# GpSimd's zero fills wait for the second half's normalised tokens, the second half of x goes first on its queue, and the engines' orders are planned anew

## The chip, the cores and the metric

The kernel runs on all 8 cores of one Trainium2 chip, each core on its own sequence of 512 tokens with 128 features. The metric is the device time of the slowest core in microseconds (us), as a median over runs; lower is better.

## The reference

Two blocks, one after the other. For x of 8 sequences x 512 tokens x 128 features, each block computes

```
xn = layernorm(x)
s  = attention(xn)          # 16 heads of 8; block 0: rotary embedding, causal; block 1: biases, a slope per head times distance
g  = silu(ffn(xn))          # block 0: the one expert of 8 with the highest gate score; block 1: two experts of 8, hidden 256
x  = x + s * g
```

All in float32. Each block needs the layer norm of its input, then queries and keys, then scores, their maxima, the softmax products, and beside that the gate and the experts.

## The kernel before, in words

**Tiles.** x is held as 128 partitions x 4 blocks of 128 features. The four blocks are treated as two halves of 256 tokens (`HALVES`, `blocks_of`). Half 0 of x is loaded by SyncE's queue (L673), which then loads the packs of weights and tables in the order qk, rope, rows, gatev, second, expert0 (L676). Half 1 of x is loaded by ScalarE's queue (L898), behind a small load of 4 x 512 numbers, `fixed` (L897).

**The start of block 0.** VectorE fills `warm_in`, `neg_half` and `max_part`, then goes through its planned order. For each half, step "ln" takes the statistics (L1092, L1096) and the variance (L1099); GpSimd raises it to the power -1/2 (L1258, `ln_rstd`); step "xn" on VectorE subtracts and scales, one instruction for each block of 128 tokens (L1106). TensorE transposes the two blocks (L739), ScalarE copies the result to `xnT` (L907), and TensorE makes the four projections of that half (L749): keys, keys with neighbours swapped, queries, queries swapped. VectorE multiplies them by cosine and sine (L1124) and adds (L1131), the sum is split in a high and a low part (L916, L1137), TensorE spreads these over the rows of each head with 0/1 matrices (L777, L778), and from copies of that the scores are multiplied (L794).

**The zero fills.** The key tile `k_heads` (4 groups of heads x 4 x 512 for each partition) must be zero outside a head's own rows. Steps "zero": ScalarE fills groups 0 and 1 with four copies of a zero tile (L959), GpSimd fills groups 2 and 3 with one memset of 128 x 2048 each (L1252). SyncE then stores the fixed rows (L690) over the zeros: once for group 0, once for groups 1 to 3, and waits for the fills of those groups ahead of each. Before its planned steps ScalarE copies the identity (L900), waits for the load `fixed` and casts it (L902).

**What sets the orders.** Every engine runs a list of steps, `ORDER`. A planner at the top of the file computes the five lists when the kernel is built: `work()` gives each step its time on its engine, what it needs, and a rank; `list_schedule()` simulates the engines and lets each take, of the steps that can start soonest, the one with the lowest rank. The ranks come from the table `RANK` (L134) less `RANK["path"]` times the length of the chain behind the step; the times at which loads are taken to land stand in `LOADED` (L122). Where TensorE is planned idle, "warm" steps fill it with products nobody reads (L742). The semaphores that steps wait on are worked out from the same lists, so another order changes what an engine does next, not what any step computes. In `work()` the zero fills of GpSimd need step "ln" of half 1 (L160); in the program they wait for nothing and start when GpSimd's list reaches them.

**The rest.** Score tiles go from TensorE (L794) to VectorE for the row maxima (L1180 in block 0, with the causal mask; L1183 in block 1), GpSimd splits the maxima (L1267, L1269), TensorE transposes them (L802), VectorE adds them to the queries (L1188), TensorE makes the scores again the other way round (L810), ScalarE takes the exponential (L983), GpSimd masks the diagonal tiles in block 0 (L1276), TensorE multiplies with the values (L828). The experts of block 0 are L1283 on GpSimd and L870 on TensorE, those of block 1 L884, L1010 and L893. At the end of block 0 a half goes through L845 (transposed attention output) and L854 (output weights), the sum with x, and then layer norm, projections and keys of block 1 for that half.

Of the kernel before, what the change touches and what calls it, by code (L numbers as in the profile page):

```python
# [50 lines left out]
def blocks_of(half):  # L51
    return slice(HALF * half, HALF * half + HALF)
# [58 lines left out]
def place(t, kb):  # L111
# [5 lines left out]
PE, ACT_E, DVE, POOL, SP, QUEUE = "tensor", "scalar", "vector", "gpsimd", "sync", "queue"  # L117
# [1 line left out]
SEEN = {PE: 0.05, ACT_E: 0.034, DVE: 0.034, POOL: 0.1, SP: 0.1}  # L119
OVERLAP = {PE: 0.0, ACT_E: 0.105, DVE: 0.084, POOL: 0.047, SP: 0.0}  # L120
SWITCH, RELOAD, DRAIN = 0.1, 0.105, 0.17
LOADED = {"x0": 3.9, "x1": 4.2, "qk": 5.2, "rope": 7.9, "rows": 9.0, "gatev": 10.3, "second": 12.0,   # L122
          "expert0": 14.0, "w1": 45.0, "w2": 50.0}
ACT_FROM = 4.0
XE_FROM = 0.475
XE_EVERY = 0.718
# [5 lines left out]
SLACK = {PE: 0.0, ACT_E: 0.0, DVE: 0.0, POOL: 0.083, SP: 0.0}  # L132
STICK = 0.3
RANK = {  # L134
# [5 lines left out]
    "hid": 170.98, "slopes": -19.0, "gating": (-143.79, 78.96), "tail": (81.34, 258.52), "reader": (-55.48, 81.62),  # L140
    "piece": -20.54, "kz": (32.15, 151.66), "fixed": -142.67, "half": 188.41, "path": 60.31, "near": 7.72,
    "near_each": -3.09, "later": -47.06, "zero": 76.38, "ones": (-217.71, 163.54),
}


def work():
# [4 lines left out]
    def add(step, rank, needs, *chain, reader=None):  # L151

        for n, (engine, us) in enumerate(chain):
            todo[step, engine] = us, list(needs), rank if n == 0 or reader is None else reader
            needs = [(step, engine)]

    add(("slopes", 1), RANK["slopes"], ["rows", (("s", 0, 0, 0, 0), DVE)], (DVE, 1.15))
    for g in range(GROUPS):
        for engine, step in zero_steps(g):
            add(step, RANK["zero"] + 2 * g + (step[3] or 0), [ACT_FROM] if engine == ACT_E else [(("ln", 0, 1), POOL)],  # L160
                (engine, 1.03 if engine == ACT_E else 1.85))
    for n, groups in enumerate(FIXED_FOR):
        add(("fixed", 0, n), RANK["fixed"] + n, [(step, engine) for g in groups for engine, step in zero_steps(g)], (SP, 0.75 * MEMBERS), (QUEUE, 2.3))
    for l in LAYERS:
# [7 lines left out]
        for t in HALVES:  # L172
            piece = RANK["piece"] * t if l else RANK["later"] * t
# [16 lines left out]
        for t in HALVES:  # L190
            piece = RANK["piece"] * t if l else RANK["half"] * t
# [26 lines left out]
            else:  # L218
                chunk = lambda n: (n // (E * NF), n // NF % E, n % NF)
                for n in range(E * NF):  # L220
                    at = E * NF * t + n
                    step, r = ("h", l, *chunk(at)), b + piece + RANK["h"][0] + RANK["h"][1] * n
# [12 lines left out]
        for t in HALVES:  # L235
            piece = RANK["piece"] * t if l else RANK["later"] * t
            for g in range(GROUPS):
                for n in "qk":
                    r = b + (piece + RANK["chain"][l] + 2 if g == 0 else MEMBERS * g + RANK["sel"][l] + (0 if l else piece))
                    reader, split = sel_reader(n, g), placed_at_once(l, n, g, t)  # L240
# [25 lines left out]
        for n, (t, g) in enumerate(sequence):  # L266
            pieces = key_pieces(l, t)
            rows = [(("fixed", 0, fixed_with(g)), QUEUE), (("sel", l, "q", g, t), sel_reader("q", g))] + [(("sel", l, "k", g, piece), ACT_E) if placed_at_once(l, "k", g, piece) else (("kz", l, piece), QUEUE)
                                                               for piece in pieces]
            base = b + MEMBERS * n  # L270
            for m in range(MEMBERS):
                for i, blocks in enumerate(S_PARTS[l][t]):
                    step = ("s", l, t, MEMBERS * g + m, i)
# [6 lines left out]
                reader=base + MEMBERS + soon)  # L280
            for i, blocks in enumerate(T_PARTS[l][t]):
                for m in range(MEMBERS):
                    step = ("st", l, g, t, i, m)
# [11 lines left out]
                for kb, c, q0 in blocks:  # L295
                    step = ("pv", l, g, t, kb)
# [67 lines left out]
def list_schedule():  # L364
# [3 lines left out]
    for task, (us, needs, rank) in todo.items():  # L368
        tasks = [n for n in needs if isinstance(n, tuple)]
        missing[task], ready_at[task] = len(tasks), max([LOADED.get(n, n) for n in needs if n not in tasks], default=0.0)  # L370
        for n in tasks:
# [102 lines left out]
def steps_of(engine, *kinds):  # L474

    return [s for s in ORDER[engine] if any(s[:len(k)] == k for k in kinds)]
# [83 lines left out]
def two_layer_kernel(nc, x, packs, fixed, rows_dram, out):  # L560
    ctx = ExitStack()
    with ctx:
# [4 lines left out]
        x_in, x_mid = (sb(n, [P, NBLK, D]) for n in ("x_in", "x_mid"))  # L567
# [19 lines left out]
        xn = sb("xn", [P, NBLK, D])  # L587
# [20 lines left out]
        hid = [sb(f"hid{i}", [P, HCOLS]) for i in range(HID)]  # L608
# [13 lines left out]
        x_loaded = [ctx.enter_context(nc.semaphore(f"x_loaded{h}")) for h in HALVES]  # L622
# [12 lines left out]
        xn_done = sig(DVE, "xn_done", ("xn",), per=HALF)  # L635
# [258 lines left out]

        @block.scalar
        def _(act):
            act.dma_start(fixed_s, fixed).then_inc(fixed_loaded, 16)  # L897
            act.dma_start(x_in[:, blocks_of(1)], x[:, blocks_of(1)]).then_inc(x_loaded[1], 16)  # L898
            act.wait_ge(ident_step, 2)
            nc.scalar.copy(identr[:], ident[:]).then_inc(consts, 1)  # L900
            act.wait_ge(fixed_loaded, 16)
# [1 line left out]
            for step in ORDER[ACT_E]:  # L903
# [26 lines left out]
                elif kind == "sel":  # L930
                    n, g, t = step[2:]
# [8 lines left out]
                    else:  # L940
# [4 lines left out]
                        else:  # L945
                            if l == 0:
                                engine = zero_steps(g)[0][0]
# [3 lines left out]
                            for m in range(MEMBERS):  # L951
                                rows = slice(ROWS * m, ROWS * m + MAX_ROW)
                                ins = nc.scalar.copy(k_heads[rows, g, m, c], W.bank(step)[rows, c])  # L953
                    ins.then_inc(W.free_sem(step), 1)
                elif kind == "zero":
                    g, i = step[2:]
# [18 lines left out]
                elif kind == "st":  # L975
                    g, t, i, m = step[2:]
# [8 lines left out]
                elif kind == "oc":  # L985
                    g, t = step[2:]
# [254 lines left out]
        @block.gpsimd  # L1241
        def _(pool):
            nc.gpsimd.memset(ident[:], 1.0).then_inc(ident_step, 1)
            pool.wait_ge(ident_step, 1)
            nc.gpsimd.affine_select(out=ident[:], in_=ident[:], compare_op=ALU.is_equal, fill=0.0, base=0, pattern=[[1, P]],
                                    channel_multiplier=-1).then_inc(ident_step, 1)
            for step in ORDER[POOL]:
                kind, l = step[0], step[1]
                if kind == "ones":
                    nc.gpsimd.memset(v_ext[0][:], 1.0).then_inc(ones_set[0].sem, 1)  # L1250
                elif kind == "zero":
                    nc.gpsimd.memset(k_heads[:, step[2]].rearrange("p m n -> p (m n)").bitcast(F32), 0.0).then_inc(heads_zeroed[POOL].sem, 1)  # L1252
                elif kind == "ln":
                    b = blocks_of(step[2])
                    if step == steps_of(POOL, ("ln",))[0]:
                        pool.wait_ge(halves, 1)
                    pool.wait_ge(*var_done.at(step))
                    nc.gpsimd.tensor_tensor(ln_rstd[l][:, b], ln_var[l][:, b], neg_half[:, b], ALU.pow).then_inc(rstd_done.sem, 1)  # L1258
                elif kind == "mx":

                    g, t = step[2:]
                    if step == steps_of(POOL, ("mx",))[0]:
                        pool.wait_ge(zeroed, 1)
                    pool.wait_ge(*W.emptied(last_of(DVE, [("s", l, t, MEMBERS * g + m, i) for m in range(MEMBERS) for i in range(len(S_PARTS[l][t]))])))
                    b = blocks_of(t)
                    hi, lo = (max_part[:, g, b, :, MAX_ROW + n] for n in range(2))
                    nc.gpsimd.tensor_copy(hi, row_max[:, g, b]).then_inc(max_hi_done.sem, 1)  # L1267
                    pool.wait_ge(*max_hi_done.at(step))
                    nc.gpsimd.tensor_tensor(lo, row_max[:, g, b], hi.bitcast(F32), ALU.subtract).then_inc(max_lo_done.sem, 1)  # L1269
                elif kind == "pv":  # L1270

                    g, t, kb = step[2:]
                    i, c, _ = place(t, kb)
                    pool.wait_ge(*W.emptied(last_of(ACT_E, [("st", 0, g, t, i, m) for m in range(MEMBERS)])))
                    v = probs_of(0, g, t)[:, i, :, c:c + P]
                    nc.gpsimd.affine_select(out=v, in_=v, compare_op=ALU.is_ge, fill=0.0, base=0, pattern=[[0, MEMBERS], [1, P]],  # L1276
                                            channel_multiplier=-1).then_inc(mask_done.sem, 1)
                elif kind == "xe":
                    t, e = step[2:]
                    c = cols_of(t)  # L1280
                    pool.wait_ge(*W.emptied(("xnT", l, t)))
                    pool.wait_ge(spread_in[l, t, e], 16)
                    nc.gpsimd.tensor_tensor(spread[e][:, c], xnT[l][:, c], spread[e][:, c], ALU.mult).then_inc(xe_done.sem, 1)  # L1283
                elif kind == "bias":
                    t = step[2]
                    b = blocks_of(t)
                    pool.wait_ge(loaded["second"], 16)
                    pool.wait_ge(*W.emptied(("gT", 1, t)))
                    nc.gpsimd.tensor_tensor(x_res[:, b], g_tok[1][:, b], col["bo"].unsqueeze(1).to_broadcast([P, HALF, D]), ALU.mult)\
                      .then_inc(bias_step.sem, 1)  # L1290
                    pool.wait_ge(*bias_step.at(step, 1))
                    nc.gpsimd.tensor_tensor(x_res[:, b], x_res[:, b], x_mid[:, b], ALU.add).then_inc(bias_step.sem, 1)
# [68 lines left out]
```

## Time and profile before

| | us |
|---|---|
| median of 3 runs of the kernel | 171.06 (170.57 to 171.97) |
| span of the profiled execution, slowest core (core 4) | 168.9 |
| spans of its other cores | 164.2 to 167.4 |
| median less that span | 2.16 |
| TensorE busy on core 4 | 158.0 (94% of the span), 13.38 of it warm products |
| VectorE, ScalarE, GpSimd busy on core 4 | 119.5, 103.7, 47.7 |

A span runs from the first to the last instruction of a core. For the profiled execution only its spans are listed, with no device time of its own, so the distance of 2.16 us between the slowest span and the median stands for what lies around a span. Busy times count instructions only, not waits. A row of the trace's timeline gives start, duration, engine, line, operation, output and inputs, and in brackets how long the engine had been idle and what released it. Neighbouring instructions of one kind can be merged in one row, whose duration then covers them all.

### The profile page before, as it was taken

How to read it: one execution, taken by the hardware profiler on the slowest of the kernel's cores; microseconds unless marked ns; L12 is line 12 of the kernel's file. 1: busy time of each engine (PE TensorE's matmuls, PEld its weight loads, DVE VectorE, ACT ScalarE, POOL GpSimd, SP SyncE). 2: the span in 40 equal slices, each digit the busy share in tenths (PEclk: the TensorE clock that was granted, in tenths of full speed). 3: DMA queues.
4: the chain of work that ended last, by engine and by line, in shares of the span. 5: the costliest groups of instructions: out<-in, count | busy, mean ns of one | idle time of the engine just before them, and what ended most of it. 6: DMA issues, size and time to landing. Idle time of an engine off the chain costs nothing.

```text
span 168.9 us, 4096 instructions; the slowest of 8 cores (164.2 to 168.9 us)
## 1 busy us (share of the span) xinstructions
PE 158.0 (94%) x1250; PEld 123.9 (73%) x1250; DVE 119.5 (71%) x368; ACT 103.7 (61%) x240; POOL 47.7 (28%) x93
## 2 busy tenths in 40 slices
PE   7649989999999999999998999999999999999991
PEld 3238767879698967857875886889879878786850
DVE  6655959998899898375558895898929884961132
ACT  5820599645293728976367257888359916676940
POOL 5650000478996311220160014700000000400003
PEclk9956999999999999999999999999999999999999
DMA  5871024433990000003420261000000000000001
GB/s 122 234 269 20 0 50 98 139 77 106 251 411 25 0 4 0 4 0 70 104 51 19 55 201 53 0 0 4 0 4 2 0 4 0 0 4 0 0 0 62
DMA packets 7387, 10.31 MB, mean 61 GB/s; under 512 B 900, under 2 KB 6404, under 8 KB 7112
## 3 DMA queue, kind: packets, MB, share of 16 engines
q1 hardware_dynamic: 7216, 9.93, 20.9%
q8 instruction: 11, 0.18, 0.5%
q10 hardware_dynamic: 152, 0.14, 0.3%
q14 instruction: 8, 0.07, 0.1%
HBM read 8.36 MB, written 0.29 MB: 51 GB/s over the span
## 4 chain that ended last, share of the span: by engine, by line
PE 80%; DVE 9%; ACT 3%; DMA 2%; issue 2%; POOL 1%; POOLq 0%; ACTq 0%; DVEq 0%
PE bank L810 15%; PE bank L794 15%; PE bank L828 15%; PE bank L884 8%; PE bank L893 8%; PE bank L870 4%; PE bank L749 4%; DVE bank L1180 3%; DMA x_in<-in_x 2%; PE bank L837 2%; DVE xn L1106 2%; PE bank L758 2%; PE bank L802 2%; ACT k_heads L953 1%; PE bank L876 1%
## 5 line engine op out<-in xcount | busy, mean ns | idle before, releaser
L983 ACT ACTIVATE probs<-bank 128x512 f32<-128x512 f32 (+1 forms) x112 | 55.3, 573 | 8.8 <-PE bank L810 6.9
L794 PE MATMUL bank<-k_heads,q_rows 128*128 128x512 f32 (+3 forms) x128 | 51.8, 435 | 1.1 <-ACT k_heads L953 1.0
L1183 DVE TENSOR_REDUCE row_max<-bank 128x1 f32<-128x512 f32 x64 | 42.2, 688 | 12.1 <-PE bank L794 11.2
L810 PE MATMUL bank<-q_maxed,k_heads 128*128 128x256 f32 x224 | 41.5, 290 | 0.2
L810 PEld LDWEIGHTS bank<-q_maxed,k_heads 128*128 128x128 f32 x224 | 36.4, 189 | 5.2 <-issue 1.2
L1180 DVE CUSTOM_DVE_ANT_0 bank<-bank,in_second_s 128x256 f32<-128x256 f32 (+1 forms) x64 | 30.2, 514 | 3.9 <-PE bank L794 3.3
L794 PEld LDWEIGHTS bank<-k_heads,q_rows 128*128 128x128 f32 x128 | 22.8, 189 | 5.1 <-issue 3.2
L828 PE MATMUL bank<-probs,v_ext 128*32 128x256 f32 (+1 forms) x448 | 25.5, 367 | 0.0
L1267 POOL CAST max_part<-row_max 128x8 fp32r<-128x8 f32 x16 | 3.2, 198 | 76.3 <-DVE row_max L1183 49.8
L1010 ACT ACTIVATE hid<-bank 128x256 f32<-128x256 f32 x32 | 12.3, 395 | 14.9 <-PE bank L884 14.4
L1283 POOL TENSOR_TENSOR spread<-xnT,spread 128x256 f32<-128x256 f32 x28 | 19.8, 737 | 3.8 <-DMA spread<-expert_rows 3.8
L828 PEld LDWEIGHTS bank<-probs,v_ext 128*32 128x32 f32 x448 | 13.8, 109 | 9.4 <-issue 2.3
L893 PE MATMUL bank<-hid,in_w_s 128*128 128x256 f32 x64 | 18.8, 386 | 0.1
L884 PE MATMUL bank<-spread,in_w_s 128*128 128x256 f32 x64 | 18.4, 381 | 0.0
L992 ACT COPY o_sb<-bank 128x256 f32<-128x256 f32 x16 | 6.0, 376 | 17.5 <-PE bank L828 17.5
L742 PE MATMUL warm_ps<-warm_in 128*128 128x384 bf16 x50 | 13.4, 391 | 1.3 <-DVE warm_in L1027 1.3
L893 PEld LDWEIGHTS bank<-hid,in_w_s 128*128 128x128 f32 x64 | 10.7, 189 | 1.9 <-ACT hid L1010 0.8
L1276 POOL TENSOR_SCALAR_AFFINE_SELECT probs<-probs 128x512 f32<-128x512 f32 x16 | 9.9, 643 | 7.1 <-ACT probs L983 7.1
L884 PEld LDWEIGHTS bank<-spread,in_w_s 128*128 128x128 f32 x64 | 10.9, 190 | 0.9
L1203 DVE RECIPROCAL o_rcp<-bank 128x8 f32<-128x8 f32 x16 | 3.2, 203 | 9.5 <-PE bank L837 9.5
L870 PE MATMUL bank<-spread,in_expert_s 128*128 128x256 f32 x32 | 9.4, 384 | 0.0
L1180 DVE DVE_READ_ACCUMULATOR2_ANT row_max<- 128x1 f32 x64 | 9.1, 143 | 0.0
(124 smaller groups left out, 190.0 us busy)
## 6 DMA issues: line engine op xcount, KB each, us to landing
spread<-expert_rows SPq DMA_DIRECT2D x28, 128.0 KB, 3.6
in_w_s<-in_w SPq DMA_DIRECT2D x2, 1024.0 KB, 8.8
k_heads<-k_rows SPq DMA_DIRECT2D x8, 96.0 KB
in_second_s<-in_second SPq DMA_DIRECT2D x1, 645.5 KB, 8.5
in_rope_s<-in_rope SPq DMA_DIRECT2D x1, 512.0 KB, 5.9
in_expert_s<-in_expert SPq DMA_DIRECT2D x1, 512.0 KB, 9.3
k_heads<-k_rows SPq DMA_DIRECT2D x4, 72.0 KB
in_rows_s<-in_rows SPq DMA_DIRECT2D x1, 258.5 KB, 6.6
```

The source lines that it names most:

```text
L742: pe.matmul(warm_ps[:, 0:WARM_COLUMNS], warm_in[:, 0:P], warm_in[:, 0:WARM_COLUMNS], start=True, stop=True)
L794: mm = pe.matmul(bank[:, c:c + n], q_rows[:, g, P * qb:P * qb + P], k_heads[:, g, m, 0:n], start=True, stop=True)
L810: mm = pe.matmul(bank[:, c:c + queries(t, q0)], k_heads[:, g, m, P * kb:P * kb + P], q_maxed[:, g, q0:HCOLS * (t + 1)], start=True, stop=True)
L828: mm = pe.matmul(bank[ROWS * m:ROWS * m + ROWS, HCOLS - n:HCOLS], v_ext[l][:, kb, MEMBERS * g + m, :], probs_of(l, g, t)[:, i, m, c:c + n] ...
L870: pe.matmul(bank[:, 0:HCOLS], col["expert0"][:, D * e:D * e + D], spread[e][:, cols_of(t)], start=e == 0, stop=e == E - 1)\
L884: pe.matmul(bank[:, 0:HCOLS], col["w1"][:, c], spread[e][:, cols_of(t)], start=True, stop=True).then_inc(full, 1)
L893: pe.matmul(bank[:, 0:HCOLS], col["w2"][:, c], hid_of(t, e, f)[:], start=first, stop=last).then_inc(y1_step.sem, 1)
L983: nc.scalar.activation(probs_of(l, g, t)[:, i, m, 0:n], W.bank(step)[:, 0:n], ACT.Exp, scale=1.0 / SQRT_DK)\
L1010: nc.scalar.activation(hid_of(t, e, f)[:], W.bank(step)[:, 0:HCOLS], ACT.Relu).then_inc(W.free_sem(step), 1)
L1180: ins = dve.tensor_tensor_reduce(out=scores, in0=scores, in1=col["causal"][:, SEQ - n:SEQ], scale=1.0, scalar=LOWEST, op0=ALU.add, op1=ALU ...
L1183: ins = dve.tensor_reduce(most, scores, AX.X, ALU.max)
L1283: nc.gpsimd.tensor_tensor(spread[e][:, c], xnT[l][:, c], spread[e][:, c], ALU.mult).then_inc(xe_done.sem, 1)
```

## The change

There are four edits.

1. Ahead of the first zero fill, GpSimd waits until VectorE has written the normalised tokens of half 1 (both blocks). The planner's need of the fills is changed to the same step.
2. On ScalarE's queue the load of x's half 1 is issued ahead of `fixed`.
3. `LOADED` has new times for six loads.
4. `RANK` has new numbers throughout, so that the planner makes new lists for the five engines.

```diff
-LOADED = {"x0": 3.9, "x1": 4.2, "qk": 5.2, "rope": 7.9, "rows": 9.0, "gatev": 10.3, "second": 12.0, 
-          "expert0": 14.0, "w1": 45.0, "w2": 50.0}
+LOADED = {"x0": 3.3, "x1": 3.9, "qk": 5.4, "rope": 7.9, "rows": 9.0, "gatev": 9.8, "second": 12.0,
+          "expert0": 13.3, "w1": 45.0, "w2": 50.0}
...
 RANK = {
-    "k": (-109.69, -26.84), "mT": (-32.19, -80.42), "layer": 100.0, "chain": (-96.46, -211.97),
...
-    "near_each": -3.09, "later": -47.06, "zero": 76.38, "ones": (-217.71, 163.54),
+    "k": (502.04, -259.39), "mT": (-151.43, -202.94), "layer": -102.48, "chain": (-579.95, -1471.18),
...
+    "path": 258.03, "near": 1741.67, "near_each": -154.63, "later": 612.44, "zero": 454.5, "ones": (666.5, 21.62),
 }
...
-            add(step, RANK["zero"] + 2 * g + (step[3] or 0), [ACT_FROM] if engine == ACT_E else [(("ln", 0, 1), POOL)],
+            add(step, RANK["zero"] + 2 * g + (step[3] or 0), [ACT_FROM] if engine == ACT_E else [(("xn", 0, 1), DVE)],
                 (engine, 1.03 if engine == ACT_E else 1.85))
...
         def _(act):
+            act.dma_start(x_in[:, blocks_of(1)], x[:, blocks_of(1)]).then_inc(x_loaded[1], 16)
             act.dma_start(fixed_s, fixed).then_inc(fixed_loaded, 16)
-            act.dma_start(x_in[:, blocks_of(1)], x[:, blocks_of(1)]).then_inc(x_loaded[1], 16)
...
                 elif kind == "zero":
+                    if step == steps_of(POOL, ("zero",))[0]:
+                        pool.wait_ge(*xn_done.at(("xn", 0, 1)))
                     nc.gpsimd.memset(k_heads[:, step[2]].rearrange("p m n -> p (m n)").bitcast(F32), 0.0).then_inc(heads_zeroed[POOL].sem, 1)
```

## Rows read from the trace of the kernel before

**Rows 1.** The page of core 4: granted clock in 40 slices, chain of waits
```profile
PEclk9956999999999999999999999999999999999999
...
PE 80%; DVE 9%; ACT 3%; DMA 2%; issue 2%; POOL 1%; POOLq 0%; ACTq 0%; DVEq 0%
```

**Rows 2.** Spans and mean granted clock of four cores
```profile
core 2: 167.4 us, clock 0.990
core 3: 166.2 us, clock 0.998
core 4: 168.9 us, clock 0.980
core 5: 164.2 us, clock 1.000
```

**Rows 3.** Line 749, block 0's projections, cores 2 to 5 in turn (ns; first and last start)
```profile
L749 PE MATMUL bank<-xnT,in_qk_s x16: 379/379/462, 10.2 to 13.9; 128*128 128x256 f32 x16
...
L749 PE MATMUL bank<-xnT,in_qk_s x16: 379/379/462, 10.9 to 14.6; 128*128 128x256 f32 x16
...
L749 PE MATMUL bank<-xnT,in_qk_s x16: 379/494/634, 12.4 to 17.7; 128*128 128x256 f32 x16
...
L749 PE MATMUL bank<-xnT,in_qk_s x16: 379/379/463, 9.3 to 13.0; 128*128 128x256 f32 x16
```

**Rows 4.** Timeline of core 4: start us, duration us, engine, line, operation
```profile
3.29 0.61 ACT L902 CAST fixed_r<-x_mid 4x512 fp32r<-4x512 f32 x1
...
3.81 3.88 ACT L959 CAST k_heads<-warm_in 128x1024 fp32r<-128x1024 bf16 x4
3.94 0.17 DVE L1099 TENSOR_SCALAR ln_var<-ln_mv 128x2 f32<-128x2 f32 x1
...
5.53 0.49 DVE L1092 BATCH_NORM_STATS2 ln_stat<-x_in 128x6 f32<-128x128 f32 x2 [1.41 <-DMA x_in<-in_x]
...
6.34 0.59 DVE L1106 TENSOR_SCALAR xn<-x_in,ln_mv,ln_rstd 128x128 f32<-128x128 f32 x2
6.51 0.72 POOL L1258 TENSOR_TENSOR ln_rstd<-ln_var,neg_half 128x2 f32<-128x2 f32 x1 [1.52 <-DVE ln_var L1099]
...
7.18 3.55 POOL L1252 MEMSET k_heads<- 128x2048 f32 x2
7.27 3.60 DVE L1106 TENSOR_SCALAR xn<-x_in,ln_mv,ln_rstd 128x128 f32<-128x128 f32 x2 [0.33 <-POOL ln_rstd L1258]
7.59 0.36 ACT L907 COPY xnT<-bank 128x256 f32<-128x256 f32 x1
...
10.95 0.66 PE L739 MATMUL bank<-ident,xn 128*128 128x128 f32 x2 [3.31 <-DVE xn L1106]
```

**Rows 5.** Line 1106 on core 5: min/median/max ns, first and last start
```profile
L1106 DVE TENSOR_SCALAR xn<-x_in,ln_mv,ln_rstd x4: 340/968/1790, 5.7 to 6.9; 128x128 f32<-128x128 f32 x4
```

**Rows 6.** Windows, core 4 twice, core 2: length, busy of PE, PEld, DVE, ACT, POOL, granted clock, DMA share, GB/s
```profile
11.00:16.90 5.90, 5.90 (x21) 4.78 (x22) 2.50 (x7) 1.29 (x3) 0.00 (x0) 0.61 0.27 78
23.00:162.00 139.00, 137.88 (x1147) 110.34 (x1147) 101.79 (x315) 90.89 (x214) 38.88 (x80) 1.00 0.19 52
...
76.00:80.00 4.00, 4.00 (x16) 3.44 (x16) 1.20 (x5) 1.14 (x3) 0.00 (x0) 0.65 0.29 59
```

**Rows 7.** DMA issues of core 4: KB each, us from issue to landing
```profile
x_in<-in_x SPq DMA_DIRECT2D x1, 128.0 KB, 2.3
x_in<-in_x ACTq DMA_DIRECT2D x1, 128.0 KB, 4.1
```

**Rows 8.** Timeline of core 4: VectorE beside GpSimd in the scores
```profile
37.04 0.70 DVE L1180 CUSTOM_DVE_ANT_0 bank<-bank,in_second_s 128x512 f32<-128x512 f32 x1
...
37.30 2.13 POOL L1283 TENSOR_TENSOR spread<-xnT,spread 128x256 f32<-128x256 f32 x3
```

**Rows 9.** Chain of core 4 at the handover of half 1: start us, us
```profile
78.54 0.37 PE bank L845 x2
...
90.11 0.78 PE bank L794 x2
```

More of the change, by code:

```diff
@@ L134 @@
 RANK = {
[5 rows of a table removed]
-    "hid": 170.98, "slopes": -19.0, "gating": (-143.79, 78.96), "tail": (81.34, 258.52), "reader": (-55.48, 81.62),
-    "piece": -20.54, "kz": (32.15, 151.66), "fixed": -142.67, "half": 188.41, "path": 60.31, "near": 7.72,
-    "near_each": -3.09, "later": -47.06, "zero": 76.38, "ones": (-217.71, 163.54),
[5 rows of a table added]
+    "y1": (1087.97, 52.58), "hid": -1072.64, "slopes": -51.41, "gating": (-653.19, 2028.2), "tail": (1539.15, 989.77),
+    "reader": (-72.55, 3060.1), "piece": -1098.29, "kz": (-616.55, 368.78), "fixed": -35.46, "half": 358.67,
+    "path": 258.03, "near": 1741.67, "near_each": -154.63, "later": 612.44, "zero": 454.5, "ones": (666.5, 21.62),
 }
```

8 rows, old and new, of the table RANK are left out of this document.

## The prediction

> **What bounds the kernel now.** I read the spans of all cores first, then the page of the slowest, then its timeline up to the first scores, and last the same stretch on other cores. The page says where the end comes from: the chain of waits lies 80% on TensorE [rows 1], and between 23 and 162 us TensorE is busy for 137.88 of 139 us [rows 6]. So once the scores run, there is next to no hole to close, and a core ends a fixed time after TensorE gets going. The cores show that directly, because they start at different times. The first projection starts at 10.2, 10.9, 12.4 and 9.3 us on cores 2 to 5 [rows 3], and the spans are 167.4, 166.2, 168.9 and 164.2 us [rows 2]. The differences, which I call the rest, are 157.2, 155.3, 156.5 and 154.9 us. The starts differ by 3.1 us and the rests by only 2.3, and core 5, first to start, is first to end. A microsecond gained ahead of the first projection is therefore a microsecond at the end, as long as nothing behind it has a time of its own.
>
> What makes the start late stands in the timeline of core 4 [rows 4]. VectorE has the power for half 1 at 7.23 us and begins to normalise it at 7.27. The same two instructions took 0.59 us for half 0. Here they take 3.60 us, and they end at 10.87, as GpSimd's two zero fills, begun at 7.18, end at 10.73. On core 5 the longest single one is 1790 ns against 340 [rows 5], which is one fill and not two. So an instruction of this kind is held while a fill runs, and how many fills go first is chance. TensorE waits 3.31 us for it. Afterwards it is granted 0.61 of its clock between 11.0 and 16.9 us [rows 6], a mix of its two levels of 1.2 and 2.4 GHz. That happened after it had been idle; core 3, which shows the normal 379 ns in its projections [rows 3], was spared it.
>
> **The change part by part.** *Half 1 first on its queue.* Its load took 4.1 us from issue behind `fixed`, half 0's took 2.3 [rows 7]. VectorE waited 1.41 us for it, and its order is statistics 0, statistics 1, then normalising 0, so both halves were held. Now it is issued some 0.58 us earlier (one issue) and together with half 0. It can't take less than 2.3 us nor, going by the row, more than 4.1. Issued at 0.81 it lands between 3.1 and 4.9. I take 3.6, near the row of the load that is first on its queue, with half a microsecond for the two sharing the engines. If half 0 slips by those 0.5 us as well, its statistics end at 4.6 in place of 4.11 [rows 4]. Half 1 follows in 0.9 (5.53 to just after 6.34): 5.5. Normalising half 0 is done by 6.1. The power, 0.72 on GpSimd, is done by 6.3, and normalising half 1 in 0.59 by 6.9.
>
> The Trainium skill has a rule that speaks against this edit. "DMA: Bandwidth & Descriptors", section "Issuing engines are not separate DMA queues", says that transfers from different issuing engines run on the same DMA engines and interleave. By that rule half 0 pays for what half 1 gains, as my 0.5 us already allow; on this trace the row of 4.1 us is such a transfer, sharing with SyncE's loads.
>
> *The wait.* The fills start at about 7.0 instead of 7.18 and end at 10.6 instead of 10.73. So SyncE, whose fixed rows for groups 1 to 3 and moves of keys stand behind them, loses nothing. Queued behind the waiting fill on GpSimd there is nothing that was wanted before 16.9 us, where it was idle from 11.0 on [rows 6]. What is normalised at 6.9 instead of 10.87 is the gain: 3.6 us held (3.60 to 0.59 is 3.0) and the rest from the load.
>
> What runs beside the fills now is the rotary work on VectorE. The trace of before has none of it beside a fill. Its lower bound is nothing: a mask-and-maximum instruction with one input from PSUM and one from SBUF, as the rotary products have, ran at its usual 0.70 us beside 2.13 us of GpSimd [rows 8]. Its upper bound is that it is held like the normalising until the fills end at 10.6. With the first product ready at 8.9 that is 1.7 us. I take nothing, as the row nearest in kind shows nothing. The page "SBUF — State Buffer" of the Trainium skill, section "SBUF: two separate sides", calls the shared port an exclusive lock, taken by VectorE's 2-port modes, or by two SBUF inputs only against a GpSimd operation that reads SBUF. By it a fill holds none of the rotary instructions; the 3.60 us of the normalising agree with the lock, and the rest no row shows.
>
> *What is late next: ScalarE.* Its four zero copies end at 7.69 and the copy of half 0's transpose follows at 7.59 (ends are modelled) [rows 4]. Before, that had 3 us of slack. Now the transposes are ready at about 6.7 and 7.5, and this copy decides. `fixed` is now second on the queue, and ScalarE's cast of it (3.29) precedes everything. If it lands with half 1 the cast starts near 4.0, 0.7 later. At worst it takes 4.1 us from an issue at 1.39, so 5.5, which is 2.2 later. With four zero copies still ahead, the copy ends at 7.95 plus 0.7, and the projections start at 8.7 (10.2 at the worst). If the new order lets the copy in between zero copies, they start at 7.3 to 7.7. I can't read which from the table of ranks, and take 8.2.
>
> *The clock.* With TensorE waiting no more than about a microsecond, I expect full clock in the projections. It is not added to the sum, because the rest of cores 2, 3 and 5 already has it.
>
> *New ranks and loading times.* They reach every step. With 98% of TensorE's time filled after 23 us they have little to win there. What they can lose is bounded below. I take zero for them, for the whole span. Half a clock can also fall elsewhere: core 2 was granted 0.65 between 76 and 80 us [rows 6], which is why its rest is 157.2 and not 155. With eight cores I expect one to meet that again, and take its rest.
>
> *Sum.* 8.2 + 157.2 = 165.4 us of span on the slowest core, against 168.9: 3.5 us less. Only spans are given for the profiled execution. The median of the runs, 171.06, lies 2.16 above the slowest of them. So the time is 165.4 + 2.16 = 167.5 us (2.1% less).
>
> **The rivals.** *A: the small load ends last.* `fixed` lands at 5.5 and the order keeps the zero copies ahead of the transposes. Start 10.1, span 10.1 + 157.2 = 167.3, time 169.5: within 1%. For it: half 1's 4.1 us, second on the queue. Against: `fixed` is 8 KB, and the queue ahead of it is lighter.
>
> *B: the new orders uncover the handover between the blocks: slower.* From the transposed attention output of half 1 at 78.54 to its first scores at 90.11 are 11.6 us [rows 9]. Of these TensorE needs at least 2.5 for the chain's own products: this transpose 0.37, the next 0.66 as at the start [rows 4], four projection products of 0.38 [rows 3]. The rest is filled with the experts' products or is waiting. An order that puts those elsewhere leaves up to 9.1 us open: 167.5 + 9.1 = 176.6. It gives a time slower than before from 3.5 us uncovered, and by more than 1% from 5.3. For it: every rank has changed, and two VectorE steps in the wrong order there are enough. Against: the planner fills whatever it sees empty, and it sees this chain.
>
> *C: more than the start.* The copies go in between, the start is 7.3, and the clock doesn't fall at the handover, so the rest is 155.3 as on core 3. Span 162.6, time 164.8. For it: three of the four rests lie below 157.2. Against: the slowest of eight decides.
>
> *D: the wait only moves the stall.* The rotary products are held for 1.7 us: span 167.1, time 169.3. For it: the fill is unchanged and now lies beside the longest VectorE work of the start. Against: rows 8.
>
> **How the numbers follow.** Forecast 0.58, with a range of its own from 166.2 (start 7.0 on the same rest) to 169.0. A 0.14, B 0.08, C 0.14, D 0.06. What can be told from no change is about 1%, so 169.35 and 172.77 are the bounds. Faster: the forecast, C, and half of D and a little of A, together 0.78. Same: 0.15, most of A, half of D and the small forms of B. Slower: 0.07. The range of 8 in 10 goes from C's 164.8 to 170.0, past A.
>
> **What would show it.** Right: VectorE's normalising of half 1 at about 0.59 us for the two, the fills directly behind it, the first projection at 8.2 (7.3 to 8.7) on all cores within half a microsecond, granted clock 1.00 up to the scores, and the rest near 155 to 157. The load of half 1 lands by 3.6 and ScalarE's cast starts near 4.0. Wrong: a cast at 5.5 (A), rotary products of more than 0.43 us or standing still until the fills end (D), or holes in TensorE's row between 70 and 90 us (B). The forecast falls if the rest of the slowest core leaves 155 to 157.5 by more than a microsecond.

## The result and the profile after

The changed kernel took 187.63 us in the median of 5 runs (186.55 to 187.98), the kernel before 171.06. The ratio is 1.094 (95% interval 1.088 to 1.100): slower by 9%, where 2.1% faster was forecast. Ratios here and below compare only executions of the fast state, so a ratio can differ a little from the quotient of the two medians, which take in all executions. What marks the changed kernel is TensorE's granted clock: in each of these five executions most cores were granted about 0.81 of the full clock nearly throughout. The exceptions were pairs of cores: in one execution cores 2 and 3 had spans of 166.3 and 163.4 us at clocks of 0.979 and 0.986, in another cores 4 and 5 had 166.7 and 166.9 us at 0.974 and 0.973, with the other six at 184 to 186 us and 0.81 to 0.83.

Whether the start did what was forecast stands in the timeline of core 3, the slowest, to be held against [rows 4]:

```profile
4.05 0.62 ACT L902 CAST fixed_r<-x_mid 4x512 fp32r<-4x512 f32 x1 [0.61 <-DMA x_mid<-in_fixed]
...
4.57 2.94 ACT L959 CAST k_heads<-warm_in 128x1024 fp32r<-128x1024 bf16 x3
...
5.83 1.31 DVE L1106 TENSOR_SCALAR xn<-x_in,ln_mv,ln_rstd 128x128 f32<-128x128 f32 x4
...
7.20 3.55 POOL L1254 MEMSET k_heads<- 128x2048 f32 x2 [0.70 <-DVE xn L1106]
...
7.41 0.36 ACT L907 COPY xnT<-bank 128x256 f32<-128x256 f32 x1
7.67 1.04 ACT L959 CAST k_heads<-warm_in 128x1024 fp32r<-128x1024 bf16 x1
7.91 3.26 PE L749 MATMUL bank<-xnT,in_qk_s 128*128 128x256 f32 x14 [0.23 <-ACT xnT L907]
...
8.70 1.28 DVE L1124 TENSOR_TENSOR probs<-bank,in_rope_s 128x256 f32<-128x256 f32 x3 [1.55 <-PE bank L749]
9.89 0.42 DVE L1131 TENSOR_TENSOR probs<-probs 128x256 f32<-128x256 f32 x1
```

All four normalising instructions now take 1.31 us together, where the last two alone took 3.60. The fills begin when they are done. ScalarE's cast starts at 4.05, the new order puts the copy of half 0 in after three of the four zero copies, and the first projection starts at 7.91, against 9.3 to 12.4 before [rows 3]. Three rotary products take 1.28 us beside a fill, 0.43 each, and their sum (L1131) 0.42, as without a fill: on core 4 of the kernel before, where the fills had ended, the products took 0.416 to 0.425 us and the sums 0.415 to 0.421.

What went wrong comes four microseconds later. These are windows of the same core in the columns of [rows 6]; the granted clock is the third number from the right:

```profile
8.00:12.00 4.00, 4.00 (x22) 3.31 (x22) 3.30 (x11) 2.23 (x5) 2.75 (x2) 1.00 0.89 299
12.00:14.00 2.00, 2.00 (x14) 1.07 (x13) 1.98 (x10) 1.51 (x5) 0.00 (x0) 0.83 0.19 32
14.00:22.00 8.00, 8.00 (x61) 6.96 (x60) 7.46 (x44) 7.24 (x20) 0.57 (x3) 0.81 0.22 42
22.00:30.00 8.00, 8.00 (x37) 7.65 (x37) 4.82 (x28) 4.80 (x12) 1.98 (x7) 0.51 0.85 159
...
40.00:165.00 125.00, 124.99 (x877) 99.51 (x876) 83.22 (x213) 70.06 (x161) 26.48 (x55) 0.80 0.15 38
165.00:184.00 19.00, 16.19 (x142) 12.81 (x141) 7.30 (x20) 11.88 (x26) 3.34 (x6) 0.93 0.04 15
```

The clock is 1.00 until 12 us, 0.83 in the next two, and then 0.81. That is no mix: it stands at 0.81 in each single window of 2 us from 14 to 22 us, between the two levels of 1.2 and 2.4 GHz. Only near the end does it rise, to 0.93 on average over the last 19 us. Ahead of the fall, TensorE had run the projections without a pause from 7.9 us. All eight cores of this execution fell between 12.0 and 13.0 us of their own time. Nothing in the trace names what lowers it. Inside the state a core can still drop to half, as here at 22 to 30 us with 0.51.

### The profile page after: what moved, and what is told of

Same layout as the page of the kernel before. It is cut to its first block, busy times and chain, and to the rows that moved or that the text cites. A ratio compares the mean times of both kernels' runs of the same rounds, so it can differ in the third digit from the quotient of the medians.

```text
span 184.1 us, 4064 instructions; the slowest of 8 cores (182.5 to 184.8 us)
## 1 busy us (share of the span) xinstructions
PE 177.1 (96%) x1234; PEld 139.7 (76%) x1234; DVE 122.5 (67%) x368; ACT 105.8 (57%) x240; POOL 47.7 (26%) x93
## 4 chain that ended last, share of the span: by engine, by line
PE 83%; DMA 5%; SPq 4%; ACT 3%; issue 1%; DVE 1%; ACTq 0%; DVEq 0%
PE bank L828 15%; PE bank L794 15%; PE bank L810 15%; PE bank L884 10%; PE bank L893 9%; PE bank L870 5%; PE bank L749 3%; SPq L706 3%; DMA k_heads<-k_rows 3%; PE bank L837 3%; PE bank L802 2%; ACT k_heads L959 2%; DMA x_mid<-in_fixed 1%; SPq L717 1%; PE bank L777 1%; PE bank L876 1%
## 5 line engine op out<-in xcount | busy, mean ns | idle before, releaser
L794 PE MATMUL bank<-k_heads,q_rows 128*128 128x512 f32 (+3 forms) x128 | 59.9, 499 | 1.8 <-DMA k_heads<-k_rows 1.8
L810 PEld LDWEIGHTS bank<-q_maxed,k_heads 128*128 128x128 f32 x224 | 41.7, 223 | 3.9
L810 PE MATMUL bank<-q_maxed,k_heads 128*128 128x256 f32 x224 | 44.4, 313 | 0.0
L794 PEld LDWEIGHTS bank<-k_heads,q_rows 128*128 128x128 f32 x128 | 26.5, 221 | 7.2 <-issue 4.4
L828 PE MATMUL bank<-probs,v_ext 128*32 128x256 f32 (+1 forms) x448 | 29.1, 415 | 0.0
L884 PE MATMUL bank<-spread,in_w_s 128*128 128x256 f32 x64 | 22.2, 451 | 0.0
L893 PE MATMUL bank<-hid,in_w_s 128*128 128x256 f32 x64 | 21.6, 437 | 0.0
L884 PEld LDWEIGHTS bank<-spread,in_w_s 128*128 128x128 f32 x64 | 13.7, 232 | 1.8
L742 PE MATMUL warm_ps<-warm_in 128*128 128x384 bf16 x34 | 9.8, 429 | 1.3 <-DVE warm_in L1027 1.3
L1188 DVE TENSOR_TENSOR q_maxed<-bank,q_rows 128x256 fp32r<-128x256 f32 x16 | 6.7, 418 | 1.8 <-PE bank L802 1.7
```

Source lines behind the costliest of these rows:

```text
L794: mm = pe.matmul(bank[:, c:c + n], q_rows[:, g, P * qb:P * qb + P], k_heads[:, g, m, 0:n], start=True, stop=True)
L810: mm = pe.matmul(bank[:, c:c + queries(t, q0)], k_heads[:, g, m, P * kb:P * kb + P], q_maxed[:, g, q0:HCOLS * (t + 1)], start=True, stop=True)
L828: mm = pe.matmul(bank[ROWS * m:ROWS * m + ROWS, HCOLS - n:HCOLS], v_ext[l][:, kb, MEMBERS * g + m, :], probs_of(l, g, t)[:, i, m, c:c + n] ...
L884: pe.matmul(bank[:, 0:HCOLS], col["w1"][:, c], spread[e][:, cols_of(t)], start=True, stop=True).then_inc(full, 1)
L893: pe.matmul(bank[:, 0:HCOLS], col["w2"][:, c], hid_of(t, e, f)[:], start=first, stop=last).then_inc(y1_step.sem, 1)
```

## The experiments

Eighteen runs were made in five groups, on four chips, which I count from the second on; the chip of the first measurement isn't known by number and may be one of them. The runs of one group shared a chip and its runs of the kernel before. I call an execution of one pair of cores (0 and 1, 2 and 3, 4 and 5, 6 and 7) *fallen* when one of its cores has a mean clock under 0.88. No pair lay near that line: fallen cores have 0.80 to 0.875, all others 0.92 to 1.00. For the changed kernel, 18 of 20 pairs had fallen in the first measurement.

**Taking the change apart (second chip).** The two program edits on the kernel before, with its orders untouched, then each alone, and the new orders alone.

```diff
 # e3: the wait alone; e4: half 1 of x first alone; e1: both, on the kernel before with RANK and LOADED as before
+                    if step == steps_of(POOL, ("zero",))[0]:
+                        pool.wait_ge(*xn_done.at(("xn", 0, 1)))
...
+            act.dma_start(x_in[:, blocks_of(1)], x[:, blocks_of(1)]).then_inc(x_loaded[1], 16)
             act.dma_start(fixed_s, fixed).then_inc(fixed_loaded, 16)
-            act.dma_start(x_in[:, blocks_of(1)], x[:, blocks_of(1)]).then_inc(x_loaded[1], 16)
 # e2: the changed kernel with both of these taken back
```

e1, both: 

> The kernel before with the wait and with half 1 of x first on its queue; orders and ranks as before. Theory S (an early start of TensorE on all cores at once is what brings the granted clock down to 0.81): the first projections start near 8 us on every core, the clock falls to 0.81 soon after and stays, time 182 to 188 us. Theory O (the new orders are what brings it down): the clock stays at 0.98 to 1.00, time 166 to 168.5 us, 3 us or more below before.

Measured: 167.59 us, ratio 0.982 (0.977 to 0.987), no pair fallen in 16. Theory S's forecast was missed: an early start on all cores was not enough to bring the clock down on this chip. The changed kernel itself was not run on this chip, and the third to fifth chips show below that some hardly make it fall. So what these four runs say of the fall is little; what they say of the time at full clock stands.

e2, new orders alone: 

> The kernel after without the wait and with half 1 of x second on its queue: new orders alone. VectorE is held by the fills again, so TensorE starts at 9.3 to 12 us. Theory S: clock near 0.99, time 165 to 171 us. Theory O: clock 0.82 as after, time 185 us or more.

Measured: 173.73 us, ratio 1.019 (1.013 to 1.025), clocks of 0.948 to 0.999, none fallen in 16. Neither theory had this time: no fall, but slower than before by 3.1 us by itself.

e3, the wait alone: 

> The kernel before with the wait alone, old orders. Normalising of half 1 takes 0.6 us. Theory S: start at 8 to 9 us, still spread over the cores by the load of half 1; clock at 0.81 in most executions, 182 us or more. Theory O: 166.5 to 169 us at a clock of 0.98 to 1.00.

Measured: 168.18 us, ratio 0.986 (0.981 to 0.992), none fallen in 16, as theory O had it.

e4, the load alone: 

> The kernel before with half 1 of x first on its queue, and no wait, old orders: the fills still hold VectorE for one or two fills. Both theories: TensorE still idles 1.5 to 3.5 us for the second transposes, clock 0.98 to 1.00, time 169.5 to 171.5 us. Under S a small part of the executions may be at 0.81.

Measured: 171.28 us, ratio 1.001 (0.996 to 1.005). As expected, nothing: half 1 is there earlier, but the fills start earlier with it and still hold VectorE, on core 5 with 3535 ns for one normalising instruction. The load is worth 0.6 us, but only together with the wait (168.18 to 167.59).

So with the old orders the change is a gain of 3 us on the kernel before, of nearly the size forecast. Core 5, the slowest core of e1:

```profile
4.72 3.88 ACT L959 CAST k_heads<-warm_in 128x1024 fp32r<-128x1024 bf16 x4
...
5.80 1.31 DVE L1106 TENSOR_SCALAR xn<-x_in,ln_mv,ln_rstd 128x128 f32<-128x128 f32 x4
...
8.50 0.62 ACT L907 COPY xnT<-bank 128x256 f32<-128x256 f32 x2
...
9.00 2.40 PE L749 MATMUL bank<-xnT,in_qk_s 128*128 128x256 f32 x10 [1.02 <-ACT xnT L907]
```

Here all four zero copies are ahead of the copies of the transposes, and TensorE waits 1.02 us for ScalarE. The starts of e1's cores lie at 8.5 to 9.0 us and the spans at 163.6 to 165.4:

```profile
core 2: 164.1 us, clock 0.999
core 3: 163.6 us, clock 1.000
core 4: 163.8 us, clock 1.000
core 5: 165.4 us, clock 0.990
```

**Which part of the start (third chip).** The changed kernel once more, then without one edit at a time, and with a pause.

```diff
 # a2: x's half 1 second on the queue again; a3: without the wait; a4: the changed kernel with
                     n, t = step[2:]
+                    if step == steps_of(PE, ("proj",))[0]:
+                        pe.wait_ge(*heads_zeroed[POOL].at(steps_of(POOL, ("zero",))[-1]))
```

a1, unaltered: 

> The changed kernel, nothing altered, on the chip and beside the kernel before as measured here. If the granted clock of 0.81 comes with the kernel, 186 to 188 us at 0.82 on nearly all cores. If it came with the chip or the moment of the first measurement: 167 to 173 us at 0.95 to 1.00, as with the new orders alone.

Measured: 8 of 24 pairs fallen, in 5 of 6 executions; the median is 186.53 us. The one execution with no fallen pair took 167.96 us. So the first measurement was no accident of a moment, and the kernel has two times: about 168 us where no pair falls, 185.7 to 187.2 where any does.

a2, half 1 second: 

> The changed kernel with half 1 of x second on its queue again: new orders and the wait. Start some 0.5 us later and spread over the cores by the load. Theory J (new orders and an early, unbroken start together bring the clock to 0.81): 0.82 and 185 us or more, perhaps not in every execution. Theory K (it takes all cores within half a microsecond of each other): mostly 0.95 to 1.00 and 167 to 172 us.

Measured: 3 of 40 pairs, in 2 of 10 executions, each of them 187.9 us; median 170.54 us. Fewer than in a1, and not none, which is nearer to what K expected.

a3, no wait: 

> The changed kernel without the wait: new orders and half 1 first. Normalising is held by one or two fills, the second transposes come 1.8 to 3.6 us late, while the projections of half 0 may run before. Theory J and K: the start is broken by an idle TensorE, so no 0.81, clock 0.95 to 0.99, 170 to 175 us.

Measured: 0 of 40 pairs, 173.68 us, ratio 1.011 (1.006 to 1.016).

a4, late start: 

> The changed kernel, but TensorE's first projection waits until GpSimd's fills are done (near 10.8 us), on all cores alike: 3 us of idle TensorE ahead of the same dense run. Theory J: the break is what spares the clock: no 0.81, 169 to 175 us. Theory K: all cores start together, so 0.81 stays, 187 us or more. Theory M (the new orders as such draw more once they run at full clock): 0.81, 187 us or more.

Measured: 0 of 16 pairs, 173.14 us, ratio 1.013 (1.007 to 1.018).

On one chip, with the same orders, the fallen pairs go from 8 in 24 to none in 56 when the start is broken, be it by the fills or by a plain wait. That is what these four show. Theory M, that the new orders draw too much as such, falls with a3 and a4; and K with a4, where the cores still start together (10.2 to 11.0 us) and none fell, though in four executions only. What is left is J: on this chip the early, unbroken start has a part in it.

**Old orders beside new (fourth chip, twice, and a fifth).** c1, d1 and g1 are the changed kernel, c2, d2 and g2 are e1's, so that both meet the same chip. c3 and g3 put a pause of about 1 us ahead of the projections, c4 and d3 take the zero products out behind the start.

```diff
 # c3, g3
+                    if step == steps_of(PE, ("proj",))[0]:
+                        pe.wait_ge(*W.emptied(("xnT", 0, 1)))
 # c4, d3
-    order[PE] = filled
+    began = next(n for n, (_, s) in enumerate(filled) if s[0] == "proj")
+    order[PE] = [f for n, f in enumerate(filled) if n < began or f[1][0] != "warm"]
```

c1: 

> The changed kernel unaltered, beside the three others on one chip: how often a pair of cores (0 and 1, 2 and 3, 4 and 5, 6 and 7) falls to about 0.82 here. Either chip so far had it in most executions: 18 of 20 pairs on the first, 8 of 24 on the second. Expected: at least one pair in most executions, 186 us where it happens, 168 us where no pair falls.

This was missed: no pair fell.

c2: 

> The wait and half 1 first, with the orders of before, on the same chip as the changed kernel. Theory O' (the start of the new orders is needed for the fall): no pair at 0.82 in any execution, 167.5 us. Theory H (any start near 8 us can fall, and its 16 pairs at full clock were the luck of that chip): some pairs at 0.82, 180 us or more in those executions.

c3: 

> The changed kernel, with TensorE's first projection waiting also for ScalarE's copy of half 1's transposes, so about 1 us of idle TensorE and a start at 8.7 us, as with the old orders. Theory G (the gap and the later start are what spares the old orders): no or far fewer pairs at 0.82, 168 to 170 us. Theory N (the content of the new order behind the start decides): pairs at 0.82 as often as in the control.

c4: 

> The changed kernel without the warm products behind the first projection (10 and more between 12 and 24 us, all reading zeros), real work untouched. Theory W (the alternation of real and zero products behind 12 us brings the fall): no pair at 0.82, 168 to 172 us. If the run of projections up to 12 us brings it: pairs at 0.82 as often as in the control.

d2: 

> The wait and half 1 first with the orders of before. If the control falls on this chip: theory O' (it takes the start of the new orders) expects no pair at 0.82 and 167 to 168.5 us; theory H (any early start falls on such a chip) expects pairs at 0.82 at a rate like the control's. If the control doesn't fall: 167 to 168.5 us under both, and nothing is told apart.

g2: 

> The wait and half 1 first with the orders of before. If the control falls here: theory O' (it takes the start of the new orders) expects no pair at 0.82 and 167 to 168.5 us; theory H (any early start falls on such a chip) pairs at 0.82 at a rate like the control's. If the control doesn't fall: 167 to 168.5 us, nothing told apart.

| kernel | median us | ratio (95%) | fallen pairs |
|---|---|---|---|
| c1, changed | 169.09 | 0.989 (0.986 to 0.993) | 0 of 24 |
| c2, old orders | 168.19 | 0.984 (0.980 to 0.988) | 0 of 24 |
| c3, pause | 170.65 | 0.994 (0.990 to 0.999) | 0 of 48 |
| c4, no zero products | 171.99 | 1.004 (1.000 to 1.009) | 0 of 52 |
| d1, changed | 170.18 | 0.985 (0.975 to 0.995) | 0 of 16 |
| d2, old orders | 167.84 | 0.979 (0.974 to 0.985) | 0 of 24 |
| d3, no zero products | 171.72 | 1.005 (1.001 to 1.008) | 0 of 48 |
| g1, changed | 169.88 | 0.995 (0.990 to 1.000) | 1 of 40 |
| g2, old orders | 168.11 | 0.984 (0.978 to 0.989) | 0 of 24 |
| g3, pause | 170.38 | 0.995 (0.991 to 0.999) | 0 of 48 |

On the fourth chip the unaltered changed kernel never fell (0 of 40 pairs over c1 and d1) and was 1% faster than the kernel before. On the fifth it fell once in 40, with 188.12 us. There the kernel before fell too, once in 92 pairs, with 189.7 us; on the second to fifth chips together that is 1 in 376. So the fall is no property of the changed kernel alone, and it can come, if rarely, without the early start. It goes with the chip, or with the moment, and the kernel together: 18 of 20, 8 of 24, 0 of 40 and 1 of 40 for the same program. Only the fourth chip was used twice, so chip and moment aren't told apart. For telling the old orders from the new ones these chips were of no use, since the control hardly fell. The old orders with both edits stand at 0 of 88, but 72 of these were on the fourth and fifth chips, where the changed kernel hardly fell, and 16 on the second, where it was never run. Nor do c3, c4, d3 and g3 say anything of the fall.

What they do show is the price of the new orders at full clock. c1, d1 and g1 are slower than c2, d2 and g2 by 0.9, 2.3 and 1.8 us, although they start 1 us earlier. The page shows where. These are the granted clocks in 40 slices of some 4 us, of c1's slowest core, core 5, and of c2's, core 7:

```profile
PEclk9999999559999999997799999999999999999998
```

```profile
PEclk9999999999999999995999999999999999999999
```

Between 20 and 42 us all 24 cores of c1, d1 and g1 drop below 0.8 in at least one slice, and none of the 32 cores with the old orders (e1, c2, d2, g2) does. The chain of waits of c1's core 5 (start, us, what) has a hole just before its drop:

```profile
19.23 0.35 SPq L717
...
21.03 0.43 SPq L717
...
21.65 0.81 SPq L706
...
23.34 0.78 SPq L706
...
24.16 5.93 DMA k_heads<-k_rows
...
30.36 0.77 PE bank L794
```

and its windows from there:

```profile
22.00:26.00 4.00, 4.00 (x32) 3.69 (x31) 3.59 (x24) 3.33 (x9) 1.64 (x4) 1.00 0.42 93
26.00:30.00 4.00, 1.65 (x23) 0.90 (x22) 3.86 (x14) 1.25 (x4) 3.41 (x6) 1.00 0.76 187
30.00:34.00 4.00, 3.64 (x25) 2.52 (x25) 2.36 (x9) 1.34 (x3) 1.64 (x4) 0.51 0.27 75
34.00:38.00 4.00, 4.00 (x19) 3.51 (x16) 2.23 (x7) 0.87 (x2) 0.93 (x2) 0.64 0.73 110
```

SyncE's new order issues five loads of the spread gate rows (L717, 128 KB each) ahead of moving half 1's keys into `k_heads` (L706). The last move lands 5.93 us after its issue. TensorE, which needs these keys for the first scores of half 1, is busy for only 1.65 of 4 us, and then runs at 0.51 and 0.64 for eight. With the old orders the same stretch keeps it at 3.85 of 4 and at 1.00, on c2's slowest core, core 7:

```profile
26.00:30.00 4.00, 3.85 (x40) 3.26 (x41) 3.75 (x22) 2.23 (x6) 2.48 (x6) 1.00 0.33 58
30.00:34.00 4.00, 4.00 (x39) 3.32 (x39) 3.81 (x20) 1.63 (x4) 3.54 (x7) 1.00 0.64 147
```

Cores 0, 1, 4 and 7 of c1 have the same hole. Cores 2, 3 and 6 don't: there TensorE stays busy and has been at 0.50 since about 22 us. So the late keys account for the hole on five cores; what starts the half clock on the other three stays open. In a1's execution without a fallen pair cores 1 and 3 have the hole too (TensorE busy for 2.22 and 1.97 of 4 us) but keep 1.00 from 18 to 38 us. Their rests, span less first projection, are 154.6 and 154.9 us, as short as the shortest of the kernel before; the other six, which drop, have 156.2 to 158.6. So it is the half clock, more than the hole by itself, that goes with the longer rests. That the loads ahead of the move make it land late is read from the order of the issues and wasn't tested by moving them alone.

c4 and d3, without the zero products, are slower still (172.0 and 171.7 us). On c4's core 5 the clock is 0.50 from 16 to 30 us: the products nobody reads behind the first projection are worth 1.5 to 2.9 us to this kernel. The pause of c3 costs 1.6 us against c1, that of g3 0.5 against g1.

The remaining expectations were these. d1: 

> The changed kernel unaltered, to see whether pairs of cores fall to 0.82 on this chip. No forecast of the rate: 18 of 20, 8 of 24 and 0 of 24 were seen. Executions without a fall: 168 to 169.5 us; with one: 185.5 us or more.

d3: 

> The changed kernel without the zero products behind the first projection. If the control falls here: theory W (their alternation with real ones) expects no pair at 0.82 and 172 us; otherwise pairs fall as often as in the control. If the control doesn't fall: 171 to 173 us and nothing is told apart.

g1: 

> The changed kernel unaltered, to see whether pairs of cores fall to 0.82 on this chip. Executions without a fall: 168 to 170.5 us; with one: 185.5 us or more.

g3: 

> The changed kernel with its first projection waiting also for the copy of half 1's transposes (about 1 us of idle TensorE, start near 8.7 us). If the control falls here: theory G (gap and later start spare it) expects few pairs or none at 0.82 and 169 to 173 us; theory N as many as in the control. If the control doesn't fall: 169 to 173 us, nothing told apart.

The best kernel found is that of e1, c2, d2 and g2: the wait and the load with the orders of before. It is faster than the kernel before in all four of its groups, by 1.6 to 2.1%.

## Why the prediction was wrong

**The step that failed is "The clock", and with it the rest of 157.2 us in the sum.** The text expected the full clock in the projections, in its list of signs "granted clock 1.00 up to the scores", and took for all that follows a rest that had the full clock already. In the projections the clock was 1.00. It fell to 0.81 at 12 us, as they ended and before the first scores at 14.9 us, and stayed. I had treated the clock as something that TensorE loses by idling and keeps by working, since the dip at the start in the trace of before followed an idle stretch. In the trace after it fell to a third value after a stretch without idling. No row of the trace of before shows that value, and no rival had it: B, the one on the slow side, sat at the handover at 70 to 90 us. That the forecast named a rest leaving 155 to 157.5 as its failure was right as a sign. Core 3's rest is 184.8 - 7.9 = 176.9.

**The second is "I take zero" for the new ranks.** At full clock they cost 0.9 to 2.3 us against the old orders with the same edits. "They have little to win there" held; what they could lose was looked for in the wrong place. The text looked at the handover at 70 to 90 us; the half clock that the new orders bring lies between 20 and 42 us, on core 5 of c1 behind a hole at 26 to 30 us.

**How the 20 us divide.** For the profiled execution, 186.55 us: the start of 7.9 in place of 8.2 gives 0.3 back, and what lies around the span is 1.75 and not 2.16, another 0.4. The rest of 176.9 against 157.2 costs 19.7, and 167.5 - 0.7 + 19.7 = 186.5. The same kernel on the fourth chip, with no pair fallen, has 167.5 - 7.4 = 160.1 as the rest of its slowest core. So 2.9 of the 19.7 belong to the orders (with the half clock that comes with them), and 16.8 to the fallen clock. This compares one profiled execution with one, on two chips; a1, with the same program on one chip, has 168.0 us without a fallen pair and 185.7 to 187.2 with one, 18 to 19 us apart.

**What held.** *The wait.* Normalising half 1 took about half of the 1.31 us of both, against 0.59 forecast, with the fills right behind at 7.20. *The load.* Over the eight cores half 1's load took 2.6 to 3.4 us from issue against 3.4 to 4.8 before, and half 0's 2.4 to 3.2 against 2.2 to 3.1, in the middle of the cores 0.4 to 0.5 more: it does pay for some of what half 1 gains. On core 3, the slowest, half 1 landed at about 4.2, not 3.6, and half 0 at 4.0. The statistics ended at 5.7 us against 5.5 reckoned, the normalising at 7.1 against 6.9. *ScalarE.* Named as late next, and it was: with the old orders TensorE waits 1.02 us for its copy and starts at 8.5 to 9.0, for which the text had 8.7 with four zero copies ahead; with the new ones at 7.2 to 7.9, for which it had 7.3 to 7.7. *Rival D* fell, as rows 8 had it: rotary products keep their 0.43 us beside a fill. The Trainium skill's "SBUF — State Buffer", section "SBUF: two separate sides", has the lock taken by two SBUF inputs only against a GpSimd operation that reads SBUF. A fill reads none, and the trace agrees: the rotary sum, with both inputs in SBUF, took 0.42 us beside the fill. *Rival A* fell: the cast started at 4.05 and not at 5.5. *The whole sum.* e1 is the change without its new orders. Its slowest span is 165.4 us and its time 167.59, against 165.4 and 167.5. That agreement is for the program edits alone and partly luck: the start was later than 8.2 by 0.8 and the rest 156.4 and not 157.2. One small slip is in the forecast's own range: a start of 7.0 on the rest of 157.2 gives 166.4, not 166.2.

**What stays open.** Whether the old orders would be spared on the first or the third chip was not settled: no run put them beside the changed kernel on a chip where it falls often. What makes one chip fall in 18 of 20 and another in 0 of 40 isn't shown by any trace. And in which way a pause at the start protects isn't shown: a3 and a4 differ from a1 in the pause, in the time of the start (9.8 us and later against 7.3 to 8.3), and in that on seven of the eight cores some projections run at half clock (634 ns; 379 at full clock).

## What to carry to other kernels

Before believing a forecast for a kernel on all eight cores that packs TensorE tighter, ask whether the granted clock stays, and measure on more than one chip: the same program took 169, 170 and 187 us here in groups on different chips. Read the clock of every core and pair in every run, and compare a fallen core with an unfallen one of the same kernel before looking for a stall. And send new orders and new waits as separate changes: the wait and the load were worth 1.6 to 2.1%, and the orders that came with them took back a third to two thirds of that at full clock. On the slowest core this goes, as its trace reads, with broadcasts put ahead of a transfer that the first scores of the next half wait for.

## What the runs showed of the hardware

The granted clock has a third value beside full and half: 0.81, which core 3 of the first measurement held from 12 to 165 us but for stretches at half clock. It came to pairs of cores: 2 and 3 at 0.98 with 0 and 1 of the same die at 0.81 to 0.83. The Trainium skill, "TensorE: Matmul & The Clock Gate", section "Part 1: The HAM clock gate", tells of a peak-current limiter that takes a whole die to 13/16 of the clock, which is 0.8125. The value agrees with these traces; that it is the whole die does not, since in 9 of the 14 executions listed with a fallen pair some pair of a die had fallen and the other not, and here the measurement decides.

A fallen clock of 0.81 did not cost 1/0.81. The experts' products of 256 columns (L884) on c1's core 5 and then on core 3 of the first measurement (min/median/max ns, first and last start):

```profile
L884 PE MATMUL bank<-spread,in_w_s x64: 377/379/636, 78.0 to 153.2; 128*128 128x256 f32 x64
```

```profile
L884 PE MATMUL bank<-spread,in_w_s x64: 432/437/634, 83.3 to 170.2; 128*128 128x256 f32 x64
```

The median product took 379 ns at full clock and 437 at 0.81, 15% more and not 23%; the longest on either core ran at half clock. The rest grew from 160.1 to 176.9 us, by 10%.
